# Two mixture-of-experts layers on one core: the up projections issued two turns ahead, and 39 and 45 slots

**Profiler page.** One profiled execution on the slowest core, in us unless ns is written; L12 is line 12 of the kernel. 1 busy time (PEld: TensorE's weight loads), 2 busy tenths in 40 slices (PEclk: granted clock), 3 DMA queues, 4 the chain that ended last, 5 costly groups with the idle time before them and its releaser, 6 DMA issues.

```text
span 1408.8 us, 21470 instructions
## 1 busy us (share of the span) xinstructions
PE 1089.2 (77%) x6029; PEld 987.2 (70%) x6030; DVE 881.8 (63%) x1051; ACT 519.3 (37%) x775; POOL 591.3 (42%) x412
## 2 busy tenths in 40 slices
PE   0078878878969898878825989997869798999761
PEld 0077877768858788767715879896858787998750
DVE  7979697984647756676763867665744534223551
ACT  3133333331144433444342434322124534334551
POOL 6746355540017656656551433210023444344442
PEclk9999888989989999989956999998989999999975
DMA  6301111111266543474646111111066867445873
GB/s 207 117 30 38 46 45 38 33 44 38 79 243 140 128 80 69 75 187 88 175 60 205 45 38 46 38 38 38 29 253 164 232 148 194 74 76 136 233 202 45
DMA packets 50292, 147.77 MB, mean 105 GB/s; under 512 B 7313, under 2 KB 7313, under 8 KB 50193
## 3 DMA queue, kind: packets, MB, share of 16 engines
q0 software_dynamic: 21824, 53.49, 19.5%
q1 hardware_dynamic: 28368, 93.19, 19.4%
HBM read 106.54 MB, written 40.11 MB: 104 GB/s over the span
## 4 chain that ended last, share of the span: by engine, by line
PE 48%; DVE 28%; issue 10%; DMA 5%; ACT 4%; DVEq 3%; ACTq 2%; POOL 0%; SPq 0%; POOLq 0%
PE h L1115 10%; PE h L1116 9%; PE h L1117 9%; DVE rec L713 6%; DVE bwd L701 5%; PE Y L1135 4%; PE Y L1131 4%; PE Y L1132 4%; DVE fwd L700 3%; DMA out_x<-yb,slot_i 3%; DVE w_lo L751 2%; DVE rec L711 2%; PE LG L1103 2%; PE GT L1123 2%; PE XT L1146 2%
## 5 line engine op out<-in xcount | busy, mean ns | idle before, releaser
L1115 PE MATMUL h<-w_hi,xTh 128*128 128x352 f32 x1112 | 393.7, 354 | 70.7 <-DVE w_lo L765 32.7
L1116 PE MATMUL h<-w_lo,xTh 128*128 128x352 f32 x1112 | 379.6, 341 | 0.0
L1117 PE MATMUL h<-w_hi,xTl 128*128 128x352 f32 x1112 | 378.2, 340 | 0.0
L1115 PEld LDWEIGHTS h<-w_hi,xTh 128*128 128x128 f32 x1112 | 228.4, 205 | 82.7 <-issue 71.1
L1116 PEld LDWEIGHTS h<-w_lo,xTh 128*128 128x128 f32 x1112 | 228.2, 205 | 0.0
L1117 PEld LDWEIGHTS h<-w_hi,xTl 128*128 128x128 f32 x1112 | 226.7, 204 | 0.0
L399 POOL DMA_INDIRECT bTs<-base_d,slot_i x86 | 110.3, 1283 | 205.7 <-DVE slot_i L940 177.4
L772 DVE TENSOR_TENSOR g<-g,h 128x352 f32<-128x352 f32 x150 | 78.0, 520 | 184.7 <-PE h L1117 174.7
L746 DVE TENSOR_TENSOR gTl<-GT,gTh 128x384 fp32r<-128x384 f32 x150 | 83.3, 556 | 159.5 <-ACT gTh L492 158.5
L409 POOL DMA_INDIRECT out_x<-yb,slot_i x46 | 88.2, 1918 | 205.1 <-ACT yb L510 165.8
L1131 PE MATMUL Y<-w_hi,gTh 128*128 128x512 f32 x417 | 170.8, 409 | 4.2 <-ACT gTh L492 3.6
(11 more groups left out here) (163 smaller groups left out, 1666.9 us busy)
## 6 DMA issues: line engine op xcount, KB each, us to landing
xacc_raw<-in_wts SPq DMA_DIRECT2D x60, 704.0 KB, 5.3
xacc_raw<-in_wts SPq DMA_DIRECT2D x30, 768.0 KB, 6.0
kb<-in_kt POOLq DMA_DIRECT2D x32, 256.0 KB, 3.1
base_d<-yb SPq DMA_DIRECT2D x32, 256.0 KB, 2.0
xacc_raw<-in_x SPq DMA_DIRECT2D x16, 256.0 KB, 6.5
x_d<-xacc_raw SPq DMA_DIRECT2D x16, 256.0 KB, 2.0
xacc_raw<-x_d SPq DMA_DIRECT2D x16, 256.0 KB, 9.5
out_x<-xacc_raw SPq DMA_DIRECT2D x16, 256.0 KB, 2.0
```

The lines of the kernel that those rows point to most:

```text
L1115: nc.tensor.matmul(ps_[par][:, 0:F], hi, w_hi[:, at:at + F], start=(c == 0), stop=False)
L1116: nc.tensor.matmul(ps_[par][:, 0:F], hi, w_lo[:, at:at + F], start=False, stop=False)
L1117: last = nc.tensor.matmul(ps_[par][:, 0:F], lo, w_hi[:, at:at + F], start=False, stop=(c == C - 1))
```

**Old kernel.**

| what | value |
|---|---|
| median of 3 runs | 1415.5 us (1411.14 to 1416.61) |
| the profiled execution | 1410.57 us, span 1408.8 us |
| TensorE busy | 1089.2 us (77% of the span) |
| VectorE busy | 881.8 us (63%) |
| GpSimd busy | 591.3 us (42%) |
| ScalarE busy | 519.3 us (37%) |
| mean granted TensorE clock | 0.908 |
| chain that ended last | PE 48%, DVE 28%, issue 10%, DMA 5% |

**Reference program.**

```python
for l in (0, 1):                       # 8 experts, then 14; 2048 tokens of 512 in B = 4 batches
    base = bi_wkv(x, k, k, w, u, cond) # forward and backward scan over t for each channel
    logits = base @ gate               # top 2 experts of each token, and their weights
    y = sum(weight[e] * (silu(base @ W1[e]) * (base @ W3[e])) @ W2[e]  for e in top2)
    y += (silu(base @ sw1) * (base @ sw3)) @ sw2     # shared expert, 704 wide, as two halves of 352
    x = x + y
# bi_wkv: ek = exp(min(k,30)); a = scan(ek*k), d = scan(ek), forward and reversed;
#         out = sigmoid(r) * num / max(den, 1e-8) * (0.8 + 0.2*tf)
```

**Change tried.** The slots are 39 and 45 instead of 40 and 46. In both stages TensorE now transposes g of this turn, does the up projection of two turns ahead, and then the down projection of this turn; in the slot stage x is transposed and split three slots ahead, the up pieces of the weights are split for slot s + 2 instead of s + 1, and six gathers instead of four are issued ahead of the loop. VectorE does the gate first in a turn. The shared stage is no longer cut into batches of eight turns: tables say in which turn a tile is finished and split, and at which of three points of a turn VectorE does which parts of the recurrence. The counters of split pieces are kept apart for up and down. Unchanged parts of the functions are left out.

```diff
-SLOTS = tuple(N * K // P + e for e in EXPERTS)
+SLOTS = tuple((N * K + (P - 1) * e) // P for e in EXPERTS)
-SLOT_UNITS = (NT * 2 + EXPERTS[0] - 4) // 4
+SLOT_UNITS = (SLOTS[0] - 3) // 4
-LATE = (3, 2, 2)
+LATE = NW // 2 - SLOT_UNITS
+        finish_in = {t: 2 * t - 3 for t in range(2, NT - 2)} | {NT - 2: HALVES - 8, NT - 1: HALVES - 8}
+        split_in = {t: 2 * t - 3 for t in range(2, NT)}
+        FOUR, SIX = ((1, 2), (3, 4), (5,), (6, 7)), ((1,), (2,), (3,), (4,), (5,), (6, 7))
+        for i in range(C):
+            for j, some in enumerate(FOUR):
+                points[0][divmod(len(FOUR) * i + j, 3)] = (C + i, some)
+        for i in range(2 * C):
+            for j, some in enumerate(SIX):
+                points[0][divmod(16 + len(SIX) * i + j, 3)] = (2 * C + i, some)
+        for i in range(LATE):
+            for j, some in enumerate(SIX):
+                points[1][divmod(len(SIX) * i + j, 2)] = (NW - LATE + i, some)
@@ gpsimd
-                for s in range(AHEAD_X):
+                for s in range(AHEAD_X + 2):
                     gather(l, s)
                 for s in range(NS):
-                    if s + AHEAD_X < NS:
-                        gather(l, s + AHEAD_X)
+                    if s + AHEAD_X + 2 < NS:
+                        gather(l, s + AHEAD_X + 2)
@@ scalar, slot
                     split_g(s + u0)
-                    split_w(l, s, DOWN_PIECES, here)
-                    if up:
-                        silu(s + (u0 + 1), 1 - par)
-                        split_w(l, s + 1, UP_PIECES[:1], next_one)
-                    if ahead:
-                        split_slot(l, s + 2, par)
-                    if up:
-                        split_w(l, s + 1, UP_PIECES[1:], next_one)
+                    if x_of:
+                        split_slot(l, s + 3, 1 - par)
+                    if silu_of:
+                        split_w(l, s + 2, UP_PIECES, ahead)
+                    split_w(l, s, DOWN_PIECES, here)
+                    if silu_of:
+                        silu(s + (u0 + 2), par)
                     copy_y(l, s, par, first)
@@ vector, shared stage
+                def turn(h):
+                    if h + 1 < HALVES:
+                        gate(h + (U[l] + 1), (h + 1) % 2)
+                    if h > 0 and h % 2 == 0:
+                        add_shared(l, h // 2 - 1)
+                    wkv_point(h, 0)
+                    for t in range(2, NT):
+                        if finish_in[t] == h:
+                            finish(l, t)
+                    split_g(h + U[l])
+                    wkv_point(h, 1)
+                    for t in range(2, NT):
+                        if split_in[t] == h:
+                            split_tile(l, t)
+                    wkv_point(h, 2)
+                    k = h - (HALVES - 8)
...
+                    if k == 6:
+                        for m in range(2 * NP, 2 * NP + UPP):
+                            static_lo(W[l] + m)
+                        know_slots(l)
@@ vector, slot
+                    if gate_of:
+                        gate(s + (u0 + 1), 1 - par)
+                    for part in mid:
+                        wkv_part(n, w_par, q, part)
                     split_g(s + u0)
+                    if x_of:
+                        split_slot(l, s + 3, 1 - par)
+                    if up_of:
+                        split_w(l, s + 2, UP_PIECES, ahead)
                     split_w(l, s, DOWN_PIECES, here)
-                    for part in mid:
-                        wkv_part(n, first, q, part)
-                    gate(s + (u0 + 1), 1 - par)
-                    split_w(l, s + 1, UP_PIECES[:1], next_one)
-                    if not (isinstance(s, int) and s + 2 >= NS):
-                        split_slot(l, s + 2, par)
-                    split_w(l, s + 1, UP_PIECES[1:], next_one)
@@ tensor, shared stage
+                def turn(h):
+                    transpose_g(h + U[l], h % 2)
+                    if h + 2 < HALVES:
+                        shared_up(h + 2)
...
+                    down(h + U[l], h % 2, h % 2 == 0, h % 2 == 1)
+                    for kind, t in through[h]:
+                        part(l, kind, t)
@@ tensor, slot
                     code = load(DOWNCODE, s)
-                    if ahead:
+                    if up_of:
                         ahead_code = load(UPCODE, s + 2)
-                        transpose_slot(l, s + 2, (k + 2) % AHEAD_X)
+                    transpose_g(s + u0, par)
+                    if x_of:
+                        transpose_slot(l, s + 3, (k + 3) % AHEAD_X)
+                    if up_of:
+                        slot_up(s + 2, par, ahead_code)
...
                     pe.wait_ge(gT_hi, s + (u0 + 1))
                     with pe.If(code > BUF1):
...
-                    if not (isinstance(s, int) and s == NS - 1):
-                        transpose_g(s + (u0 + 1), 1 - par)
-                    if ahead:
-                        slot_up(s + 2, par, ahead_code)
```

More of the change, by code:

```diff
@@ L42 @@
 AHEAD_X = 4
-SLOT_UNITS = (NT * 2 + EXPERTS[0] - 4) // 4
+SLOT_UNITS = (SLOTS[0] - 3) // 4
 SLOT_ROUNDS = SLOT_UNITS // 2
-LATE = (3, 2, 2)
-assert NW // 2 + SLOT_UNITS + sum(LATE) == NW and SLOT_UNITS % 2
+LATE = NW // 2 - SLOT_UNITS
+HALVES = 2 * NT
+assert SLOT_UNITS % 2
 E30 = float(np.float32(np.exp(np.float32(30.0))))
@@ L291, in _ @@
                         sp.dma_start(d[N:N + P, :], zrow[:, :]).then_inc(spare_zero, 16)
[L292 to L306, removed]
+                for h in range(-1, HALVES):
+                    for kind, t in through[h]:
+                        if kind == "fin":
+                            store_base(l, t, use_of[kind, t])
+                    if h > 0 and h % 2 == 0:
+                        store_acc(l, h // 2 - 1)
+                    if h == HALVES - 5:
+                        sp.wait_ge(routed, l + 1)
+                        first = sp.value_load(chosen[0:1, 0:1], min_val=0, max_val=E - 1)
+                        for p in range(NP):
+                            sp.wait_ge(dw_lo, W[l] + NP + p + 1)
+                            load_w(l, first, p, dw_in)
+                store_acc(l, NT - 1)
                 second = sp.value_load(chosen[0:1, 1:2], min_val=0, max_val=E - 1)
@@ L318, in _ @@
                 load_ahead(l, 0, UP_PIECES)
-                with sp.Fori(0, NS - 1) as s:
+                load_ahead(l, 1, UP_PIECES)
+                with sp.Fori(0, NS - 2) as s:
+                    load_ahead(l, s + 2, UP_PIECES)
                     load_ahead(l, s, DOWN_PIECES)
-                    load_ahead(l, s + 1, UP_PIECES)
-                load_ahead(l, NS - 1, DOWN_PIECES)
+                for s in range(NS - 2, NS):
+                    load_ahead(l, s, DOWN_PIECES)
             sp.wait_ge(y_out, 16 * (SLOTS[0] + SLOTS[1]))
@@ L437, in _ @@
                 if l == 0:
-                    for n in range(NW - sum(LATE), NW):
+                    for n in range(NW - LATE, NW):
                         products(n, n % 2, load=n + 2 < NW)
@@ L549, in _ @@
                     for t in range(4):
-                        part(l, "x", t, t, t)
+                        part(l, "x", t)
                 else:
@@ L570, in _ @@
                         static_hi(W[l] + m)
[L572 to L595, removed]
+                silu(U[l] + 1, 1)
+                def turn(h):
[4 more added lines that the diff above has]
+                    if h + 2 < HALVES:
+                        silu(h + (U[l] + 2), h % 2)
+                    for kind, t in through[h]:
+                        part(l, kind, t)
+                    for point in range(3):
+                        n, some = turn_parts(l, h, point)
+                        if 3 in some and n + 1 < NW:
+                            exps(n + 1, (n + 1) % 2)
                 def route(l):
@@ L607, in route @@
                         nc.scalar.activation(rB[:, 0:n], rB[:, 0:n], ACT.Exp).then_inc(rt_act, 1)
[L609 to L613, removed]
-                    static_hi(W[l] + m)
+                for h in range(HALVES):
+                    turn(h)
+                    if h == HALVES - 8:
+                        route(l)
+                    if h == HALVES - 2:
+                        act.wait_ge(h3_ps, U[l] + HALVES - 1)
+                        for m in range(2 * NP, 2 * NP + UPP):
+                            static_hi(W[l] + m)
@@ new lines, in _, with slot @@
+                act.wait_ge(unit_done, U[l] + HALVES - 1)
+                for m in range(2 * NP + UPP, 3 * NP):
+                    static_hi(W[l] + m)
+                u0 = U[l] + 2 * NT
+                def slot(s, par, silu_of=True, x_of=True, first=False):
+                    here = changed(s)
+                    if silu_of:
+                        ahead = changed(s + 2)
+                    split_g(s + u0)
+                    if x_of:
[3 more added lines that the diff above has]
+                    split_w(l, s, DOWN_PIECES, here)
```

(161 more changed lines are left out.)

212 lines of the change are left out of this document (74 added, 138 removed).

**Effect.** Run time went down by 8.2%.

The changed kernel takes 1298.0 us (median of 4 runs, 1294.42 to 1308.69), against 1416.05 us before. The ratio is 0.9185 with a 95% interval of 0.9126 to 0.9243: 118 us off. The forecast was 1350 us in a range of 1310 to 1392.

What follows compares the result with a forecast made beforehand. TensorE's waits for g, xTl and w_lo were the main cost, with VectorE's work limiting layer 0's shared stage. 73 - 20 + 8 + 11 = 72 us off 1415.5, taken as 65, gave 1350 us, range 1310 to 1392.

Steps and rivals of the forecast that it cites:

- Four fifths of TensorE's waits for g and a slot's xTl go: Slot and shared stages: of 61.4 us waiting for g and 29.6 us for xTl, some four fifths of 91 us go.
- The turns at a change of expert stay: Where an expert has one slot: VectorE's three-piece split stays; of 32.7 us waiting for w_lo, 8 us come back.
- Only idle time and slots were counted: Whole kernel: the sum 73 - 20 + 8 + 11 = 72 us off 1415.5, from waits and dropped slots.
- The waits in the shared stages go, less 20 us that VectorE's load takes back: Layer 0's shared stage: holes close, but the stage goes no faster than VectorE's work; 20 us of the 73 taken back.
- Routing and the turnover to the slots may lose some: Routing and turnover to the slots: the new order may lose some, so 65 us is taken instead of 72.
- Two empty slots at 5.4 us: Tail of each layer: one empty slot dropped, 0.75 us issue and 4.7 us scatter each, 11 us in all.
- The way to slower, gTl late: Slots: VectorE delays gTl and down pieces, 84 slots wait 1 us each, 1427 us; slower by over 0.5%: chance 0.08.

**Why the direction was right and the size wrong.**

The main cause of the 118 us is the order of the slot turn: with it alone put back on all engines the kernel took 1362.3 us instead of 1298.0, 64 us, in two about equal halves in the slots of the two layers. Second come the tables that replace the batches of eight turns in the shared stage: they were worth 30 us (1386.1 against 1356.1 us, both with the old order of the turns). Third comes the slot count with 18 us (1316.4 against 1298.0). Against them stands the deeper order in the shared stage, which costs 13 us: with it alone put back the kernel is faster, 1285.2 us (with the old slot turn the difference is 6 us, 1362.3 against 1356.1). Taken as one path the kernels add up: 1416 us before, 1386 with the new slot count, the new hand-over from the shared stage to the slots and the smaller changes around them, 1356 with the tables, 1285 with the new slot turn, and 1298 with the deeper order in the shared stage.

The forecast added up 72 us and cut them to 65; 118 us came off. TensorE's idle time fell by 69 us, near to the 72; what took the result out of the range is TensorE's busy time, which fell by 43 us and had no term in the sum.

- **Four fifths of TensorE's waits for g and a slot's xTl go, 40 us of them lying in layer 0's slots.** The step held in its mechanism. Of the 91 us the trace before has 33.1 us in that stage, less than the 40 us, and 1.6 us of them are left; a wait of 14.4 us for gTl took the place of some. The stage got 32.6 us shorter, of which the idle time is 21.6 us and the clock about 6 us; its ordinary turns went from 7.1 to 8.9 us down mostly to 6.7 us. With only the up pieces of the weights split for one slot ahead again, 23 of the 29 us that the new turn is worth there stayed, so the distance between g and x and their uses made most of it.
- **The turns at a change of expert stay, since VectorE must still split three pieces; 8 us come back.** This step failed in its mechanism. The work did stay: 42 splits of the low part in layer 1's slots, 1669 ns each after and 1666 ns before. But its length was not the turn's bound; its late start was. Before, the pieces were begun only once the up projection ahead had ended, and so the split stood in line with TensorE's work; now it has a turn of matmuls beside it. TensorE's waits for the pieces fell from 32.7 to 15.9 us over the whole span, 17 us where 8 were forecast. Three successive turns of 10.5, 9.9 and 10.4 us became 7.1, 7.4 and 6.7 us, and layer 1's slots 34.0 us shorter, 24.8 us of that idle time, where the steady turns of 6.7 us gained nothing. With only the pieces put back to one slot ahead, TensorE's waits for them in that stage rose from 9.0 to 47.5 us.
- **Only idle time and slots were counted.** This is the step that failed by the most. The sum had 73 us of waits (four fifths of 91), 20 us taken back, 8 us for the changes of expert and 11 us for the empty slots, 72 us in all, and put what the granted clock gives back at nothing, though the rows had shown 0.74 and 0.91 where TensorE waits. TensorE's busy time fell by 43 us at the same number of projections. About 26 us of it are the clock, since its work at the lower level fell from 159 to 102 us; the other 17 us were not taken apart. With the 43 us the sum would have been 115 us.
- **The waits in the shared stages go, less 20 us that VectorE's load takes back.** Wrong in its mechanism. The deeper order gained nothing there: with the up projections one turn ahead TensorE waited 21.9 us for g in layer 0's first 24 turns, with them two turns ahead 19.4 us for the next tile's xTl, with VectorE busy for 208 of 237 us. With the old order of the turns and the new tables these stages were 20 and 22 us shorter than before, and putting the batches back took 13.5 and 17.3 us of that away; the rest was not taken apart. In layer 0 the tables close the hole that VectorE had at a batch's end (14.12 us busy of 20 became 19.68), and in layer 1, where VectorE isn't full, they take away the stall in the turn where a batch's first tile was finished and split just before its use: turns of 14.5, 9.8 and 9.3 us became 7.5 us.
- **Routing and the turnover to the slots may lose some, 7 us.** Wrong in sign. From the shared stage's 25th turn to the first slot the two layers got 15.0 and 13.0 us shorter. With the old order of the turns and the batches, but the new hand-over and slot count, 7.6 and 8.2 us of that were there already; which edit made them stays open.
- **Two empty slots at 5.4 us.** Right in mechanism, small in size: 14.0 us in the drain and the tail of the traces, and 18 us by medians whose runs scatter by 15 us.
- **The way to slower, gTl late.** It is there, but small: TensorE's wait for gTl ahead of the down projection rose from 10.9 to 37.6 us over the whole span, 14.4 us of it in layer 0's slots and none in layer 1's, and 14.7 us for gTl ahead of g's transposes are new. The forecast had 84 us for it.

The granted clock is the part of this that a table of waits hides. A window of the drain before shows the one end (length, busy us by engine, granted clock, DMA share, GB/s):

```profile
720.00:740.00 20.00, 2.86 (x10) 1.72 (x10) 8.95 (x10) 7.67 (x10) 7.54 (x6) 0.50 0.35 43
```

TensorE is busy for 2.86 of 20 us at a granted clock of 0.50, which is its level of 1.2 GHz; from 1200 to 1220 us it is busy without a gap at 1.00, 2.4 GHz. Over the shared and slot stages 70 us less of idle time went with about 24 us less lost to the lower level. The Trainium skill, "TensorE: Matmul & The Clock Gate", section "HAM oscillation — how this bites in real kernels", tells of a kernel whose matmuls start at the lower level after each of its waits, so that a wait costs more than its own length. The traces agree in part: each of the 34 stretches at the lower level before, and of the 22 after, begins in idle time of TensorE or shortly behind it, but TensorE had 117 idle times of over 0.5 us before and 64 after, and most passed without such a stretch.

**What to carry to other kernels.**

For each value that one engine hands to another, ask what the consumer does between the producer's earliest start and the use; the table of waits names the engine that came last, but a late start and a long operation look the same in it. A schedule cut into batches is worth a look for itself: in the shared stage the hole of one engine and the stall of another at each cut were worth more than running further ahead, and running further ahead where VectorE was already nearly full (208 of 237 us) gave nothing. When idle time of TensorE is counted, count the work behind it too, at the clock level that its rows show.

**What the runs showed of the hardware.**

- TensorE's work at the lower clock level, 159 us of the 1089 us busy before, was spread over 34 stretches, most of them short and behind idle times of 0.7 to 5 us, and only 17 us of it lay in the drain and the tail; after the change it is 102 us in 22 stretches. Successive matmuls into h started 293 ns apart at that level and 160 ns apart at the upper one.
- An indirect scatter of 128 rows of 512 f32 shows 1.73 us on GpSimd, but the next one to the same tensor waited for its landing, 4.7 to 9.3 us, plus 0.7 us of issue. The Trainium skill, "Perfetto Trace Analysis", section "DMA Instruction — SWDGE (GPSIMD)", says that the profiled end of such an instruction is that of the descriptors and not of the data; the chain of this case agrees. At a turn of 6.7 us on TensorE these landings are near to being the next bound.
- A stage with the same instructions can run differently behind a changed one: layer 0's slots took 278.6 us with the shared stage two turns ahead and 270.7 us with it one turn ahead, though with the old slot turn they took 307.8 and 308.0 us. The cause stays open.
